# The last 512 of 4096 tokens computed densely through all 16 experts, inside a kernel that sorts tokens into expert lists

### What does this kernel compute?

```python
def attention(x, ctx):                     # query: layernorm(x); key, value: ctx
    scores = q @ k.T * D ** -0.5 + attn_mask + pad
    return (softmax(scores) @ v) @ Wo.T + bo

def ffn(x):                                # x: 4096 rows of 256
    shared = sum over 2 shared experts of gelu(x @ up_s.T) @ down_s.T
    probs = softmax(x @ router_w.T)        # 16 routed experts
    topk_p, topk_i = top_k(probs, 4)
    gate = zeros_like(probs) with topk_p at topk_i
    routed = sum over 16 experts of (gelu(x @ up_r.T) * gate) @ down_r.T   # 256 -> 128 -> 256
    return shared + routed

x = x + tanh(g_xattn) * attention(layernorm(x), ctx)
x = x + tanh(g_ffn) * ffn(layernorm(x))
```

### What was edited?

Group 7 is no longer routed through lists. The segments become groups 0 to 3 and 4 to 6: 40 and 32 pairs. For group 7 the gates of all 16 experts are made as a 128 x 16 tile for each of its 4 tiles (zero where an expert was not picked), every expert is applied to all 512 tokens (DU up, DW down, no transposes, no indirect DMA), and VectorE adds each expert's output, times the gate, to the residual in SBUF, which is then stored. The scores of a tile are issued for four row groups of TensorE in a row rather than two. All due times are new; the dense steps stand at the end of TensorE's order (expert 0 at 50930, experts 2 to 15 from 54016 to 58787, behind the last DOWN at 53834).

```diff
-ROW_GROUPS = 2
+ROW_GROUPS = 4
-SEGS = ((0, 5), (5, 8))
+SEGS = ((0, 4), (4, 7))
+ROUTED = SEGS[-1][1]
 DUE = {
     "PE": {
...
+        "DU": (50930, 52833, 54016, 54189, 54710, 54883, 55404, 55577, 56098, 56271, 56792, 56965, 57486, 57659,
+            58180, 58353,),
+        "DW": (51565, 52284, 53468, 53929, 54362, 54449, 54536, 54623, 55056, 55143, 55230, 55317, 55750, 55837,
...
-        "PT": (G, TILES, 3), "PV": (G, TILES), "SCAT": (G, TILES), "U": (G, N_SHARED),
+        "PT": (G, TILES, 3), "PV": (G, TILES), "SCAT": (ROUTED, TILES), "U": (G, N_SHARED), "COPY": (ROUTED, BPG),
+        "RK": (ROUTED,), "IDX": (ROUTED,), "X1": (ROUTED,), "OUT": (BPG,),
...
-        "FETCH": (G * TILES,), "SUM": (G * TILES,), "STORE": (G * TILES,)}
+        "FETCH": (ROUTED * TILES,), "SUM": (ROUTED * TILES,), "STORE": (ROUTED * TILES,)}
...
+            def store_out(j):
+                for t in (2 * j, 2 * j + 1):
+                    wait_free(sp, ("DW", (N_ROUTED - 1, j)))
+                    sp.dma_start(out_v[(G - 1) * TILES + t], x_res[:, (G - 1) % 2, t, :]).then_inc(out_stored, 16)
...
+            def gelu_all(e):
+                u = ("DU", (e,))
+                wait_full(act, u)
+                nc.scalar.activation(hid_s[:, e % 2, :], bank(u)[:, :], ACT.Gelu).then_inc(bank_free[BANK[u]], 1)
...
             def pick_experts(n):
...
+                if n >= ROUTED:
+                    dve.wait_ge(selected, n + 1)
+                    nc.vector.tensor_tensor(r_gate[:, :, :], r_prob[:, :, :], r_sel[:, :, :], ALU.mult).then_inc(gated, 1)
+                    dve.wait_ge(gated, 1)
+                    nc.vector.tensor_scalar(r_gate[:, :, :], r_gate[:, :, :], g_tan[:, 1:2], None, ALU.mult)\
+                        .then_inc(gated, 1)
+                    return
...
+            def gated_out(e, j):
+                u = ("DW", (e, j))
+                if e == 0:
+                    dve.wait_ge(gated, 2)
+                wait_free(dve, ("DW", (e - 1, j)) if e else ("W", (G - 1, j)))
+                wait_full(dve, u)
+                for t in (2 * j, 2 * j + 1):
+                    rows = x_res[:, (G - 1) % 2, t, :]
+                    last = nc.vector.scalar_tensor_tensor(out=rows, in0=bank(u)[:, (t % 2) * E:(t % 2 + 1) * E],
+                                                          scalar=r_gate[:, t, e:e + 1], in1=rows,
+                                                          op0=ALU.mult, op1=ALU.add)
+                last.then_inc(bank_free[BANK[u]], 1)
...
+            def all_up(e):
+                u = ("DU", (e,))
+                if e == 0:
+                    pe.wait_ge(wr_in, 16)
+                refill(u)
+                whole(bank(u)[:, :], [(w_ffn[:, N_SHARED + e, c * P:(c + 1) * P], x2_t[:, c, :]) for c in range(C)])\
+                    .then_inc(bank_full[BANK[u]], 1)
+
+            def all_down(e, j):
+                u = ("DW", (e, j))
+                refill(u)
+                wait_free(pe, ("DU", (e,)))
+                for t in (2 * j, 2 * j + 1):
+                    mm = nc.tensor.matmul(bank(u)[:, (t % 2) * E:(t % 2 + 1) * E], hid_s[:, e % 2, t * P:(t + 1) * P],
+                                          w_ffn[:, N_SHARED + e, 2 * P:4 * P], start=True, stop=True)
+                mm.then_inc(bank_full[BANK[u]], 1)
```

More of the change, by code:

```diff
@@ L93 @@
     "PE": {
[37 rows of a table removed]
-        "TURN": (27964, 28008, 28346, 28390, 29023, 29067, 29701, 29745, 30666, 30710, 31565, 31609, 32071, 32115,
[11 rows of a table removed]
-        "DOWN": (28479, 28744, 29327, 29422, 30197, 30292, 30571, 30926, 31205, 31470, 31881, 31976, 32387, 32526,
[5 rows of a table removed]
[42 rows of a table added]
+        "TURN": (24856, 24966, 25599, 25643, 26234, 26278, 26931, 26975, 27376, 27790, 28676, 28720, 29311, 29535,
[9 rows of a table added]
+        "DOWN": (25239, 25504, 26044, 26139, 26741, 26836, 27508, 27603, 28007, 28581, 29121, 29216, 29675, 30097,
[4 rows of a table added]
     },
     "ACT": {
-        "K": (864, 1004, 3901, 3961, 4508, 4678,),
@@ L152 @@
[L152 to L156, removed]
[13 rows of a table removed]
-        "COPY": (5642, 7255, 8888, 11827, 13327, 15677, 17179, 19491, 21557, 23476, 27113, 27327, 30579, 37671,
-            40482, 43886,),
@@ L172 @@
-        "X2": (5806, 7419, 9380, 11991, 13491, 15841, 17382, 19655, 21721, 23640, 27277, 27491, 31737, 37929, 40646,
-            44050,),
-        "REXP": (7888, 12468, 16241, 20032, 24010, 27868, 38515, 44382,),
-        "U": (8700, 9430, 12948, 13541, 16931, 17119, 20629, 21497, 24511, 25741, 29403, 30977, 39314, 40288, 44944,
-            45854,),
-        "TURN": (28088, 28138, 28496, 28546, 29253, 29303, 30093, 30143, 30877, 30927, 31637, 31687, 32143, 32193,
[11 rows of a table removed]
-        "DOWN": (28951, 29463, 30320, 30743, 31498, 32004, 32510, 32972, 33604, 34191, 35091, 35722, 37835, 38535,
-            39799, 40348, 41336, 42294, 42693, 43651, 44589, 45312, 45682, 46497, 48527, 49031, 49535, 50039, 50810,
-            51180, 51554, 52108, 52876, 53430, 53934, 54395, 55129, 55683, 56187, 56649,),
+        "K": (926, 1066, 3998, 4058, 4619, 4679,),
@@ new lines @@
+        "XT": (1283, 1333, 3698, 3948, 5388, 8176, 12415, 12665, 16421, 16671, 20343, 20643, 27549, 27599, 34116,
+            34534,),
+        "Q": (1687, 1860, 4770, 4987, 9329, 9502, 13561, 13621, 17453, 17513, 20963, 21223, 28035, 28609, 34968,
+            35078,),
+        "EXP": (2316, 2644, 2844, 3171, 3421, 3748, 5881, 6131, 6381, 6658, 6908, 7235, 7485, 7685, 8353, 8573,
[13 rows of a table added]
+        "COPY": (5717, 7885, 10177, 11951, 13681, 15826, 17179, 20129, 21686, 23831, 27255, 31573, 34644, 38628,),
@@ new lines @@
+        "X2": (6081, 8049, 10341, 12315, 13845, 16371, 17343, 20293, 22274, 23995, 28436, 31737, 34808, 38792, 43785,
+            47620,),
+        "REXP": (8553, 12715, 16971, 20693, 24572, 32396, 39431, 48382,),
+        "U": (8823, 9011, 12985, 13173, 16991, 17393, 21498, 22214, 24792, 25130, 34584, 34908, 40526, 40586, 48892,
+            48961,),
+        "DU": (51131, 53034, 54217, 54390, 54911, 55084, 55605, 55778, 56299, 56472, 56993, 57166, 57687, 57860,
+            58381, 58554,),
+        "TURN": (24980, 25080, 25671, 25721, 26306, 26356, 27003, 27053, 27499, 27862, 28748, 28798, 29383, 29607,
[9 rows of a table added]
@@ L192 @@
+        "DOWN": (25532, 26167, 26864, 27649, 28300, 29244, 29798, 30843, 32242, 32866, 33594, 35481, 36763, 37620,
+            38842, 39987, 40750, 42032, 43189, 43691, 44353, 44727, 45424, 45978, 46827, 47381, 47887, 48530, 49505,
+            50140, 50775, 51410, 52129, 52678, 53313, 53862,),
     },
     "DVE": {
[3 rows of a table removed]
-        "MASK": (924, 5585, 9173, 11020, 16192, 20498, 25660, 28832,),
-        "ROWS": (1246, 3309, 10493, 14432, 18291, 22528, 29152, 36385,),
[9 rows of a table removed]
-        "MAX": (2133, 2211, 2445, 2523, 3084, 3162, 3853, 5356, 5847, 5925, 6150, 6477, 7402, 7480, 8932, 9095, 9435,
[14 rows of a table removed]
@@ L223 @@
-        "GATE": (7916, 12508, 16292, 20083, 24047, 27955, 38543, 44538,),
-        "IDX": (8450, 12993, 16826, 20598, 24579, 28572, 39013, 44989,),
-        "W": (9903, 10050, 13875, 13983, 17555, 17816, 21802, 21975, 26475, 26553, 34812, 35642, 41634, 42082, 46123,
-            46714,),
-        "TABLE": (24917, 45311,),
-        "STAGE": (27299, 27609, 28285, 28432, 29022, 29090, 29637, 29894, 30571, 30809, 31141, 31233, 31817, 31909,
[5 rows of a table removed]
-        "DOWN": (28932, 29545, 30415, 31049, 31700, 32099, 32649, 33155, 33699, 34551, 35186, 36054, 37601, 38390,
-            39535, 40676, 41729, 42598, 43203, 43940, 44868, 45771, 46402, 47834, 48622, 49126, 49709, 50558, 50905,
-            51459, 52159, 52621, 53151, 53631, 54120, 54816, 55404, 55805, 56370, 56920,),
@@ L237 @@
-        "SUM": (49554, 49799, 50186, 50403, 51549, 51704, 52249, 52466, 53476, 53836, 54444, 54661, 55650, 56080,
-            56460, 56718, 57433, 57671, 57949, 58148, 58582, 58781, 59019, 59257, 59496, 59734, 59972, 60211, 60449,
-            60687, 60926, 61164,),
[3 rows of a table added]
+        "MASK": (1017, 5950, 8115, 12535, 16666, 20644, 23987, 36196,),
+        "ROWS": (1317, 3406, 10623, 14761, 18767, 24087, 29513, 36868,),
[9 rows of a table added]
+        "MAX": (2230, 2308, 2542, 2620, 3181, 3259, 5794, 5872, 6212, 6290, 6524, 6602, 7225, 7303, 7959, 8037,
[14 rows of a table added]
@@ new lines @@
+        "GATE": (8635, 12743, 17058, 20744, 24655, 32424, 39477, 48597,),
+        "IDX": (9189, 13316, 17539, 21278, 25083, 33036, 39982,),
+        "W": (9910, 10129, 13728, 13945, 17799, 17951, 22585, 22780, 27247, 28965, 35386, 36296, 42057, 42230, 49861,
+            50550,),
+        "DW": (51708, 52399, 53600, 54047, 54477, 54577, 54677, 54777, 55219, 55319, 55419, 55519, 55929, 56029,
+            56129, 56229, 56639, 56739, 56839, 56939, 57349, 57449, 57549, 57649, 58059, 58159, 58259, 58359, 58769,
```

(97 more changed lines are left out.)

### What does the profiler show before the change?

How to read it: one execution, slowest core, us unless ns; L and a number is a source line. 1 busy time by engine, 2 the same in 40 slices (tenths; PEclk the granted TensorE clock), 3 DMA queues, 4 the chain that set the end, 5 groups by cost and what they waited for, 6 DMA issues and landing times.

```text
span 643.2 us, 12044 instructions
## 1 busy us (share of the span) xinstructions
PE 530.0 (82%) x3576; PEld 442.7 (69%) x3576; DVE 392.6 (61%) x1275; ACT 393.2 (61%) x1009; POOL 312.7 (49%) x319
## 2 busy tenths in 40 slices
PE   4999998999999999996989988999893499988000
PEld 3567967878687777886879778888772478877000
DVE  3658678668969597856633364654471165667554
ACT  2486879877969688785955568987551155544000
POOL 2001027127073550720787775577777477777300
PEclk9899999899999997996989999999898599989555
DMA  6348314206133250676555655445549799897885
GB/s 205 93 94 328 68 37 155 55 27 185 12 128 88 62 153 9 81 195 191 146 179 160 189 161 152 141 125 170 175 77 192 238 332 322 301 349 286 291 280 197
DMA packets 91719, 106.62 MB, mean 166 GB/s; under 512 B 43124, under 2 KB 77434, under 8 KB 90984
## 3 DMA queue, kind: packets, MB, share of 16 engines
q1 hardware_dynamic: 77832, 72.13, 40.3%
q0 software_dynamic: 13824, 33.72, 15.0%
HBM read 61.03 MB, written 53.28 MB: 178 GB/s over the span
## 4 chain that ended last, share of the span: by engine, by line
PE 32%; POOL 21%; DMA 13%; SPq 12%; DVE 10%; issue 10%; ACT 2%; DVEq 0%; POOLq 0%; ACTq 0%
PE bank L1227 23%; POOL ys L1200 16%; POOL xs L1190 4%; DMA soft<-ys 4%; SPq L611 4%; PE bank L1303 3%; SPq L572 3%; SPq L583 3%; DMA out_rows<-xn 2%; DMA x_in<-in_x 2%; PE bank L1291 2%; PE bank L1428 2%; DMA tab_row<-tab_d 1%; PE bank L1402 1%; DVE soft L911 1%
## 5 line engine op out<-in xcount | busy, mean ns | idle before, releaser
L1200 POOL DMA_INDIRECT ys<-y_sb,early x160 | 162.6, 1016 | 63.5 <-issue 45.5
L1190 POOL DMA_INDIRECT xs<-xrow,slot x128 | 127.5, 996 | 102.8 <-DVE slot L1032 66.5
L747 ACT ACTIVATE soft<-soft,nmx 128x77 f32<-128x77 f32 x512 | 133.8, 352 | 17.9 <-DVE nmx L920 17.8
L1227 PE MATMUL bank<-x_t,w_up 128*128 128x128 f32 x640 | 87.7, 292 | 4.1 <-issue 4.1
L1227 PEld LDWEIGHTS bank<-x_t,w_up 128*128 128x128 f32 x640 | 84.5, 206 | 8.8 <-issue 7.2
L1428 PE MATMUL bank<-w_ffn,hid 128*128 x320 | 82.7, 393 | 4.9 <-ACT hid L793 3.2
L1227 PE MATMUL bank<-v_blk,soft 128*128 128x136 f32 x640 | 84.4, 289 | 1.3 <-ACT soft L754 1.2
L1227 PEld LDWEIGHTS bank<-v_blk,soft 128*128 128x128 f32 x640 | 81.1, 198 | 4.7 <-issue 3.1
L1109 DVE COPY w_up<-w_ffn 128x256 f32 x160 | 41.5, 306 | 68.3 <-PE bank L1227 40.4
L1182 POOL TENSOR_TENSOR rstd<-ve,neg_half 128x2 f32<-128x2 f32 (+1 forms) x24 | 20.0, 833 | 122.5 <-DVE ve L878 122.2
L1428 PEld LDWEIGHTS bank<-w_ffn,hid 128*128 128x128 f32 x320 | 56.6, 193 | 17.0 <-issue 11.5
(11 more groups left out here) (108 smaller groups left out, 753.9 us busy)
## 6 DMA issues: line engine op xcount, KB each, us to landing
early<-xs SPq DMA_DIRECT2D x160, 129.0 KB, 2.5
soft<-ys SPq DMA_DIRECT2D x32, 640.0 KB, 6.4
xs<-in_pad SPq DMA_DIRECT2D x34, 129.0 KB
x_in<-in_x SPq DMA_DIRECT2D x8, 512.0 KB
w_ffn<-in_wffn SPq DMA_DIRECT2D x1, 4096.0 KB, 14.2
ys<-x_res SPq DMA_DIRECT2D x8, 512.0 KB, 3.6
out_rows<-xn SPq DMA_DIRECT2D x32, 128.0 KB, 4.7
ys<-y_sb,early POOLq DMA_INDIRECT x160, 3.9
```

The costliest lines, as they stand in the source:

```text
L747: last = nc.scalar.activation(s, s, ACT.Exp, bias=nmx[:, r, HPC * c + h:HPC * c + h + 1])
L1190: nc.gpsimd.indirect_dma_start(xs[s][:, :], bass.IndirectOffsetOnAxis(ap=slot[:, n % 2, t, k:k + 1], axis=0), xrow[:, n % 2, t, k, :], Non ...
L1200: nc.gpsimd.indirect_dma_start(ys[s][:, :], bass.IndirectOffsetOnAxis(ap=xg[:, q % XG, b, E:E + 1].bitcast(U32), axis=0), y_sb[:, q % YR, ...
L1227: mm = nc.tensor.matmul(dst, lhs, rhs, start=k == 0, stop=k == len(pairs) - 1)
```

### How fast was the old version?

| what | value |
|---|---|
| time, median of 3 | 646.08 us |
| profiled execution, its own time | 645.03 us |
| its span in the trace | 643.2 us |
| TensorE matmul busy | 530.0 us (82%) |
| VectorE, ScalarE, GpSimd busy | 392.6, 393.2, 312.7 us |
| TURN, all 80 pairs, TensorE | 45.8 us |
| GpSimd scatters to `ys` (160) and to `xs` (128) | 162.6 and 127.5 us |
| chain that ended last | TensorE 32%, GpSimd 21%, DMA 13% |
| mean granted TensorE clock | 0.918 of full speed |

### What happened to the run time?

Faster: a run takes 6.1% less time than it did.

The kernel after takes 608.1 us in the median of four runs (604.51, 604.88, 611.32 and 1119.03 us), against 645.84 us before. The ratio is 0.9386 with a 95% interval of 0.9322 to 0.945, which is 606 us. In a second comparison it was 604.58 against 641.28 us, ratio 0.9433 (0.9368 to 0.9498). The change makes the kernel about 6% faster, some 37 to 40 us.

The account below looks back on a forecast made before the run. TensorE bounds the kernel until 460 us; its work of 558 us (530 + 60 − 22 − 10) plus 36.5, 15 and 6 us gives a span of about 616, a time of 618 us, range 606 to 632.

Parts of the forecast that it names:

- The second part: Wait for the second list's table and pairs: no longer behind group 7's attention, which gives TensorE work meanwhile; 18.6 us idle before.
- The way to the other side: VectorE's fixed order: a sum awaiting a late fetch blocks gated sums, TensorE stops, tail stays; 674 us; slower had chance 0.04.
- TensorE's busy time: TensorE over the whole kernel: 530 + 60 − 22 − 10 is 558 us.
- Dense experts: Sixteen dense experts on TensorE, with the matmuls of the shared experts of all eight groups: 60.2 us more work.
- Pairs: Eight pairs fewer on TensorE save a tenth of UP, DOWN and the transposes: 21.6 us.
- Scores: Score matmuls on TensorE, in four row groups instead of two, overlap further: 10 us off their 35.2 us.
- Idle time: TensorE's idle time added to its work: 36.5 us, an estimated 15 and some 6.
- early holes: TensorE's idle time before 460 us, about 36.5 us in the kernel before, added unchanged to the new sum.
- the second list's start and among its pairs: TensorE's idle time left around the second list's start and among its pairs: an estimated 15 us.
- the last gated sum and store: End of the kernel: some 6 us added to the span for the last gated sum and store.

### Why was the prediction right?

The prediction was 618 us with a range of 606 to 632: group 7 leaves the lists, its dense matmuls fill the tail in which TensorE idled, and attention fills the wait for the second list. The time is 608.1 us in the median, 606 by the ratio: inside the range at its low edge, 10 to 12 us better than forecast.

**The main cause.** Group 7's routed work left the sorted lists, and the plain matmuls that replace it are nearly free, because most of them run in a tail in which TensorE had nothing to do. The new kernel without group 7's routed experts altogether, neither in lists nor dense, took 601.25 us against 646.93 for the kernel before: 46 us are won before the dense matmuls are paid for. Putting the 58.9 us of dense matmuls in takes only 6 to 9 of these back, and 37 to 40 us remain. The reason is where they stand: 44.7 of the 58.9 us lie behind the last scatter, where the second list's last 12 tiles are fetched and summed. That tail took 42.6 us before, with TensorE idle and its granted clock at 0.50, and 42.9 us without the dense matmuls; with them it takes 49.5. With the same matmuls ahead of the last third of the pairs, the tail was bare again and the kernel took 658.73 us: they then cost 54 to 58 us, nearly their full price, and the whole gain was gone. In the kernel after, TensorE's idle time is 56.0 us less and its work 22.2 us more.

**The second part**, also forecast, is a share of these 46 us: the second list's table and pairs no longer wait for group 7's attention. Holding the second list, the dense steps and all sums back until that attention is done costs about 21 us by the ratios to the kernel before (0.9757 against 0.9433), give or take 7. Held, TensorE idled 14.9 us between 460 and 560 us, against 0.7. A first form of that experiment, which left the first list's sums in place, cost 27 to 30 us, some of it from a wait of its own making.

**The rest of the 46 us**, some 25 by subtraction, was not split by a run. Held back like this, and with all its dense matmuls, the kernel was still 2.4% faster than the kernel before. It has 8 pairs, 32 indirect DMAs and 4 fetched tiles less, and score matmuls in a better order; TensorE's work on the pairs fell by 26.4 us and on the scores by 9.3. All due times were made anew as well, and no run has the new order with the old lists, so its share stays open.

**The way to the other side** was that VectorE, in a fixed order, would stand at a sum whose fetch is late while gated sums behind it keep TensorE's banks, for 674 us. It did not come. Here is the kernel after at 560 us and later, its waits and then the chain that ended last:

```profile
engine line waited for: us in total, times, longest us
ACT hid_s L803 <- PE bank L1272: 35.3, 13, 4.6
...
DVE x_res L1136 <- PE bank L1442: 5.6, 6, 3.4
...
DVE soft L1170 <- DMA soft<-ys: 1.8, 1, 1.8
```

```profile
by line: PE bank L1442 43.7%; PE bank L1272 41.7%; DVE x_res L1136 6.7%; DVE soft L1170 1.2%; DVE soft L1172 0.9%; DVE xn L1174 0.9%; issue 0.5%; DVEq L504 0.0%
```

VectorE waits 1.8 us for a fetch in the tail and 5.6 us for TensorE, and no TensorE matmul waits for VectorE there. The dense matmuls (L1442 and L1272) are 85% of the chain: the filled tail is TensorE's. VectorE is 41.5 of 49.4 us busy in it, so the balance is close, at 0.476 us for a gated sum of 128 x 256, 64 of them. The mechanism is real all the same: in the kernel in which only the second list was held back, a sum that waited 7.0 us for its fetch held up the layernorm behind it, and TensorE idled 10.6 us for that.

**The terms of the sum.**

- TensorE's busy time was put at 558 us; it is 552.2, and 547.1 in the second profiled execution of the same kernel. Dense experts: 60 said, 58.9 measured. Pairs: 22 said, 26.4 measured (11.5 + 9.7 + 5.2). The eight pairs fewer are worth a tenth, 21.6; the further 4.8 us may come of the higher granted clock (0.964 of full speed on the mean, 0.918 before), which no run separates.
- Scores: 10 us said, 9.3 measured, but for a partly wrong reason. I gave all of it to the four row groups. With two row groups in the otherwise unchanged new kernel the scores took 28.8 us: of the fall from 35.2, 6.4 came with the new order and 2.9 with the row groups in it. Two pairs of row groups issued back to back can run as fast as four together (0.82 and 0.81 us for 16 instructions). On the whole time the two forms can't be told apart (ratios 0.9433 and, for four groups, 0.9386 and 0.9433).
- Idle time was put at 57.5 us: 36.5 in early holes, 15 around the second list's start and among its pairs, 6 for the last gated sum and store. It is 57.2 in the profiled execution, but the parts are off by 15 us each in opposite ways, and that they cancel is luck. Before 460 us it is 51.7, not 36.5: I carried the early holes over unchanged, though every due time was new. Behind 460 us it is 5.5, not 21: there I had allowed 15 us for the second list's start and pairs, and 0.8 us was left up to 506 us and none from there to 560. Why TensorE idles 16 us more from 50 to 277 us isn't settled. It idled 4.9 us less there in the execution with two row groups, but 2.6 less in the second one of the kernel after too. The wait for VectorE's head outputs (`o_n`) is the largest there, 8.2 us against 2.4 before.
- What remains between forecast and result is then the 6 us of TensorE's work, and the spread among executions: the profiled one (611.32 us) is the longest but for that of 1119.03, and the others had spans of 602.7 to 604.0 us.

**The clock.** Some idle time was paid twice in the kernel before. TensorE stood 17.8 us waiting for the first rows of the second list, and the granted clock was 0.50 (1.2 of 2.4 GHz) from 495 to 505 us and 0.58 over the next 10 us. What it costs shows in the kernel in which only the second list was held back: after 10.6 us of idle, this was its TensorE in the timeline (start us, us, line, operation, count, idle before and its releaser):

```profile
480.37 1.09 PE L1410 MATMUL bank<-ident,xrow 128*128 128x128 f32 x4 [10.58 <-DVE xrow L991]
482.23 3.57 PE L1288 MATMUL bank<-w_rt,x_t 128*128 128x16 f32 x16 [0.78 <-ACT x_t L804]
485.64 6.40 PE L1288 MATMUL bank<-x_t,w_ffn 128*128 128x512 f32 x8
```

At a granted clock of 0.50 up to 491 us and 0.94 over the last 1.1 us, the eight instructions of 512 columns took 6.40 us; in the kernel after, at full clock, eight of them take 3.60 us. The Trainium skill, "TensorE: Matmul & The Clock Gate", section "Part 1: The HAM clock gate", says that the halved rate is the default and that activity releases it; the traces agree, with 0.50 in the three tails without TensorE work (of 42.6, 42.9 and 42.1 us) and 0.98 in the filled one.

### What carries over to other kernels?

Look for the stretches in which the busiest engine has nothing, and ask which work of the kernel can be freed from the dependence that empties them. Here a part of the tokens was computed with four times the needed expert work, 59 us of matmuls, and it cost 6 to 9 us, because it needed neither lists nor indirect DMA and fitted into a tail that fetches and stores set: a fetch waits for the store that frees its buffer. The place matters more than the amount: the same dense steps placed before the last third of the pairs gave the whole gain back. When the tail is filled, stop there: it is now 49.5 us instead of 42.9, and TensorE's dense matmuls are 85% of its chain, so that more of them should cost nearly their full price, which wasn't run. Nor was the other way to treat such a tail, to shorten it with more buffers between the fetches and the stores; the DMA share was only 0.70 in the bare one.

### What did the runs show of the hardware that was not expected?

- Matmuls in different row groups (32 rows, 154 columns) overlap also when issued as two pairs one after the other: 16 instructions took 0.82 us so, 0.81 us as four groups at once, but 1.44 us in another place of the same kernel. What makes the difference isn't settled. The Trainium skill, "TensorEngine Tiling (Array Packing)", section "Theoretical Speedup", gives up to four times for a contraction of 32 rows, against up to twice for one of 64; issuing four groups instead of two brought 28.8 / 25.9 = 1.11 here.
- One kernel's profiled executions differ in TensorE's busy time by 5.1 us (552.2 and 547.1) and in the span by 9.0 us (609.4 and 600.4), so a term of that size in a sum can't be confirmed from one profile.
